# Context and x loads moved from the setup into layer 0, and top-k work spread over other engines

### Which function is being tuned?

```python
def _ln(x):
    m = x.mean(-1, keepdims=True)
    v = jnp.mean((x - m) ** 2, axis=-1, keepdims=True)
    return (x - m) * jax.lax.rsqrt(v + EPS)
...
mod = silu(cond) @ w_ada + b_ada          # 9 vectors here, 6 + 6 in layers 1 and 2
# self attention, windows of 64 tokens, rolled by 32, 16 heads of 8
h = _ln(x) * (1 + scale) + shift
x = x + gate * _self_attn(h, ...)
# cross attention on the 77 context rows
scores = jnp.einsum('bqhd,bkhd->bhqk', q, k) / sqrt(D)
top_s, top_i = jax.lax.top_k(scores, 16)
attn = softmax(top_s)
x = x + gate * (sum of attn times the chosen v) @ w_co + b_co
```

### Which lines change?

- Setup: all issues on SyncE; only the condition, the modulation, the first weights and x of groups 0 to 2; no context. A ScalarE table is loaded early, and the modulation is added in three operations instead of 21.
- Window attention: SyncE loads x of group i + 3 and context of group i + 2 within group i; VectorE takes the context's statistics, GpSimd its `rstd`.
- Top-k: SyncE loads the context again; TensorE transposes it raw and normalised, ScalarE normalises it and copies it out. The staging tile `ctxs` is gone. On ScalarE instead of GpSimd: the scaled maximum. On ScalarE instead of VectorE: the application of the layer norm. The output rows are copied out of PSUM by ScalarE, VectorE takes reciprocals of them, GpSimd multiplies.

```diff
 def setup_phase(nc, r, io):
...
-            act.dma_start(wmod[:, :], io["wmod"]).then_inc(wmod_in, 16)
-            act.dma_start(r.w[:, :], io["weights"]).then_inc(w_in, 16)
...
+            sp.dma_start(cond[:, :], io["cond"]).then_inc(s_cond, 16)
+            sp.dma_start(wmod[:, :], io["wmod"]).then_inc(s_wmod, 16)
+            sp.dma_start(r.bias[:, :], io["bias"]).then_inc(s_bias, 16)
+            load_x(sp, r, 0)
+            sp.dma_start(r.w[:, 0:first], io["weights"][:, 0:first]).then_inc(s_w0, 16)
...
+            load_x(sp, r, 1)
+            load_x(sp, r, 2)
+            sp.dma_start(r.w[:, first:at_rw], io["weights"][:, first:at_rw]).then_inc(r.w_in, 16)
+            sp.wait_ge(s_w0, 16)
...
+            nc.scalar.activation(scratch[:, :], r.neg_half[:, :], ACT.Silu).then_inc(s_warm, 1)
             act.wait_ge(cond_t, 1)
+            nc.scalar.activation(siluT[:, :], modps[:, 3, 0:B], ACT.Silu).then_inc(silu_c, 1)
...
+def load_x(engine, r, g):
+    engine.dma_start(r.x[0:T - SHIFT, G * g:G * g + G, :], r.x_v[SHIFT:T, G * g:G * g + G, :]
+                     ).then_inc(r.x_in[g % 4], 16)
+    engine.dma_start(r.x[T - SHIFT:T, G * g:G * g + G, :], r.x_v[0:SHIFT, G * g:G * g + G, :]
+                     ).then_inc(r.x_in[g % 4], 16)
 def attention_phase(nc, r, layer, kind):
...
+            def load_context(g):
+                if window:
+                    after(sp, s_cst, g - 1)
+                else:
+                    after(sp, s_rawT, g - 1)
+                    after(sp, s_cn, g - 1)
+                sp.dma_start(ctx_in[:, g % 2], r.ctx_v[:, G * g:G * g + G, :]).then_inc(s_cin[g % 2], 16)
...
             def body(i, par, first, units, pre, ln):          # SyncE
+                if window and i + 3 < NG:
+                    load_x(sp, r, i + 3)
+                if topk and ln:
+                    load_context(i + 2)
...
                 spread_keys(i + 1, 0, 1 - par, NS * i + NS // 2)
-                if cross and ln:
-                    stage_context(i + 2)
+                if window and ln:
+                    load_context(i + 2)
                 spread_keys(i + 1, 1, 1 - par, NS * i + NS)
...
+            def divide_rows(i, b):                            # GpSimd
+                m = G * i + b
+                if b % G == 0:
+                    after(pool, s_onps, i)
+                pool.wait_ge(s_rden, m + 1)
+                nc.gpsimd.tensor_tensor(on[:, b % G, :].rearrange("p (h d) -> p h d", d=D), orow[:, b % 2, :, 0:D],
+                                        rden[:, b % 2, :].rearrange("p (h a) -> p h a", a=1).broadcast_to([T, H, D]),
+                                        ALU.mult).then_inc(s_norm, 1)
...
+            def normalise_context(g):                         # ScalarE
...
+                for b in range(G):
+                    at = G * g + b
+                    last = nc.scalar.activation(ctx_n[:, b, :], ctx_in[:, g % 2, b, :], ACT.Identity,
+                                                scale=r.ctx_rstd[:, at:at + 1], bias=r.ctx_nmr[:, at:at + 1])
...
+            def ln_apply(g, bs=range(G)):                     # ScalarE, top-k
...
+                    last = nc.scalar.activation(xn[:, b:b + 1, :], r.x[:, bass.ds(G * g + b, 1), :], ACT.Identity,
+                                                scale=rstd[:, b:b + 1], bias=nmr[:, b:b + 1])
...
+            def rows_out(i, b):                               # ScalarE
...
+                nc.scalar.copy(orow[:, b % 2], r_ps[:, :].rearrange("p (h c) -> p h c", c=32)[:, :, 0:VM]
+                               ).then_inc(s_rows, 1)
...
                         n = NS * i + u
+                        act.wait_ge(s_top, n + 1)
+                        nc.scalar.activation(nmx[:, u % 2, :], top[:, u % 2, :, 0], ACT.Copy, scale=-SCALE
+                                             ).then_inc(s_dif, 1)
...
+                    if topk and ln and u == 12:
+                        normalise_context(i + 2)
+                    if topk and ln and u == 13:
+                        raw_out(i + 2)
+                    if topk and ln and u == 15:
+                        normalised_out(i + 2)
...
+                    if window and units and u in (0, 1):      # VectorE
+                        context_stats(i, (2 * u, 2 * u + 1))
+                    if window and units and u == 5:
+                        context_variance(i)
+                    if window and not first and u == 4:
+                        context_shift(i - 1)
...
+            def reciprocals(i, b):                            # VectorE, top-k
+                m = G * i + b
+                after(dve, s_norm, m - 1)
+                dve.wait_ge(s_rows, m + 1)
+                nc.vector.reciprocal(rden[:, b % 2, :], orow[:, b % 2, :, D]).then_inc(s_rden, 1)
...
+                    if topk and ln and u == 13:               # TensorE
+                        if first:
+                            pe.wait_ge(s_nrm, 2)
+                        transpose_context(i + 2)
+                    if topk and ln and u == 15:
+                        transpose_normalised(i + 2)
```

More of the change, by code:

```diff
@@ L124, in setup_phase @@
 def setup_phase(nc, r, io):
+    r.x_in = [nc.alloc_semaphore(f"x_in{k}") for k in range(4)]
+    r.w_in = nc.alloc_semaphore("w_in")
+    r.x_v, r.ctx_v = io["x"].rearrange("b t c -> t b c"), io["ctx"].rearrange("b s c -> s b c")
     with nc.cleanup_on_exit(), ExitStack() as ctx:
@@ L147, in setup_phase @@
[L147 to L150, removed]
+        s_cond, s_wmod, s_bias, s_rb, s_rw, s_w0 = (sem(n) for n in ("cond_in", "wmod_in", "bias_in", "rb_in", "rw_in", "w0_in"))
         ident_ready, const_ready, kbd_ready = sem("ident_ready"), sem("const_ready"), sem("kbd_ready")
@@ L152, in setup_phase @@
         cond_t, cond_c, silu_c = sem("cond_t"), sem("cond_c"), sem("silu_c")
-        mod_ps, mod_done, gb_done = sem("mod_ps"), sem("mod_done"), sem("gb_done")
-        raw_ps, raw_out, nrm_ps, nrm_out = sem("raw_ps"), sem("raw_out"), sem("nrm_ps"), sem("nrm_out")
-        st_done, mv_done, ve_done, rstd_done, xn_done = (sem(n) for n in ("st_done", "mv_done", "ve_done", "rstd_done", "xn_done"))
+        mod_ps, mod_bias, mod_done, gb_done = sem("mod_ps"), sem("mod_bias"), sem("mod_done"), sem("gb_done")
@@ L156, in setup_phase @@
+        s_warm = sem("warm")
         block = ctx.enter_context(nc.Block())
-        ctx_v = io["ctx"].rearrange("b s c -> s b c")
-        x_v = io["x"].rearrange("b t c -> t b c")
-        NA = 16
+        first = W_AT["q0"]
+        at_rw = W_AT["rw"] + 2 * E
         @block.sync
         def _(sp):
[L163 to L175, removed]
+            sp.dma_start(cond[:, :], io["cond"]).then_inc(s_cond, 16)
[3 more added lines that the diff above has]
+            sp.dma_start(r.w[:, 0:first], io["weights"][:, 0:first]).then_inc(s_w0, 16)
+            sp.dma_start(rb[:, :], io["router_b"].rearrange("(e a) -> e a", a=1)).then_inc(s_rb, 16)
+            sp.dma_start(r.w[:, at_rw:at_rw + E], io["weights"][:, at_rw:at_rw + E]).then_inc(s_rw, 16)
+            load_x(sp, r, 1)
+            load_x(sp, r, 2)
+            sp.dma_start(r.w[:, first:at_rw], io["weights"][:, first:at_rw]).then_inc(r.w_in, 16)
+            sp.wait_ge(s_w0, 16)
@@ L184, in _ @@
                                     ).then_inc(ident_ready, 1)
[L185 to L189, removed]
         @block.scalar
         def _(act):
-            act.dma_start(wmod[:, :], io["wmod"]).then_inc(wmod_in, 16)
-            act.dma_start(r.w[:, :], io["weights"]).then_inc(w_in, 16)
[L196 to L200, removed]
+            act.wait_ge(const_ready, 2)
+            nc.scalar.activation(scratch[:, :], r.neg_half[:, :], ACT.Silu).then_inc(s_warm, 1)
             act.wait_ge(cond_t, 1)
+            nc.scalar.activation(siluT[:, :], modps[:, 3, 0:B], ACT.Silu).then_inc(silu_c, 1)
             nc.scalar.copy(r.condT[:, :], modps[:, 3, 0:B]).then_inc(cond_c, 1)
[L203 to L211, removed]
         @block.vector
@@ L215, in _ @@
             nc.vector.memset(r.kbd[:, :, :], 0.0).then_inc(kbd_ready, 1)
[L216 to L250, removed]
@@ L251, in _ @@
-            dve.wait_ge(mod_done, 1)
+            dve.wait_ge(s_bias, 16)
+            for k in sorted(SC_A + [SC_C0] + SC_M):
+                nc.vector.tensor_scalar(r.bcol("mod", k), r.bcol("mod", k), 1.0, None, ALU.add).then_inc(mod_bias, 1)
+            dve.wait_ge(mod_bias, len(SC_A + [SC_C0] + SC_M))
+            for j in range(3):
+                n = min(8, 21 - 8 * j)
+                dve.wait_ge(mod_ps, j + 1)
+                nc.vector.tensor_tensor(
+                    r.mod[:, 8 * j:8 * j + n, :], modps[:, j, 0:n * B].rearrange("c (k b) -> c k b", b=B),
+                    r.bias[:, B_AT["mod"] + 8 * j:B_AT["mod"] + 8 * j + n].rearrange("c (k a) -> c k a", a=1)
+                    .broadcast_to([C, n, B]), ALU.add).then_inc(mod_done, 1)
@@ L252, in _ @@
+            dve.wait_ge(mod_done, 3)
```

(210 more changed lines are left out.)

17 lines of the change are left out of this document (3 added, 14 removed).

### What did one profiled run look like?

One profiled execution on the slowest core, in us unless ns is written; L12 is line 12 of the kernel. 1 busy time (PEld: TensorE's weight loads), 2 busy tenths in 40 slices (PEclk: granted clock), 3 DMA queues, 4 the chain that ended last, 5 costly groups with the idle time before them and its releaser, 6 DMA issues. The chain is left out here.

```text
span 3623.3 us, 94656 instructions
## 1 busy us (share of the span) xinstructions
PE 3124.1 (86%) x32127; PEld 2081.4 (57%) x32127; DVE 2815.1 (78%) x12664; ACT 2170.7 (60%) x5124; POOL 1200.7 (33%) x1534
## 2 busy tenths in 40 slices
PE   2999967777777769889999997889999998879999
PEld 2445534444444437656666665556666665558887
DVE  5677759999999978678887666968887765966665
ACT  1566645555555647557776565637776665646665
POOL 2000026666666656521112112531112211531221
PEclk9999978888889879989999898989999999979999
DMA  5000000000000000034444340024444431000000
GB/s 130 12 13 13 13 9 8 8 8 8 6 9 8 7 2 1 19 98 106 106 105 105 89 100 6 1 76 107 106 108 100 102 94 41 1 23 10 13 13 16
DMA packets 135427, 162.89 MB, mean 45 GB/s; under 512 B 40742, under 2 KB 85414, under 8 KB 134566
## 3 DMA queue, kind: packets, MB, share of 16 engines
q1 hardware_dynamic: 114182, 121.62, 13.5%
q0 software_dynamic: 12160, 26.04, 3.1%
q10 hardware_dynamic: 8608, 9.18, 1.0%
HBM read 13.81 MB, written 4.19 MB: 5 GB/s over the span
## 5 line engine op out<-in xcount | busy, mean ns | idle before, releaser
L1253 ACT ACTIVATE attn_pT<-attn_t 128x512 f32<-128x512 f32 (+1 forms) x1024 | 555.6, 596 | 333.9 <-PE attn_t L1510 333.8
L1370 DVE TENSOR_REDUCE attn_mx<-attn_s 128x4 f32<-128x512 f32 (+1 forms) x1024 | 549.7, 579 | 155.7 <-PE attn_s L1495 154.7
L636 ACT ACTIVATE topk_prob<-topk_s,topk_nmx 128x77 f32<-128x77 f32 x1024 | 248.3, 326 | 318.6 <-POOL topk_nmx L532 212.5
L1495 PEld LDWEIGHTS attn_s<-packed_keys,packed_queries 32*128 32x128 f32 x4096 | 280.7, 192 | 164.2 <-DVE attn_mx L1370 95.4
L1168 POOL DMA_DIRECT2D packed_queries<-attn_om x256 | 142.7, 558 | 655.7 <-ACT attn_om L1246 651.7
L1495 PE MATMUL attn_s<-packed_keys,packed_queries 32*128 32x128 f32 (+1 forms) x4096 | 346.0, 290 | 13.1 <-DVE attn_mx L1370 7.1
L1535 PE MATMUL attn_o<-attn_pT,attn_vp 128*18 128x128 f32 (+1 forms) x8192 | 331.0, 280 | 0.0
L538 POOL TENSOR_SCALAR topk_mask<-topk_work 128x308 f32<-128x308 f32 x256 | 252.9, 988 | 225.3 <-DVE topk_work L779 223.3
L927 PE MATMUL topk_t<-ident,topk_prob 128*77 128x128 f32 x1024 | 188.0, 314 | 136.7 <-POOL topk_prob L542 136.3
L1510 PE MATMUL attn_t<-packed_queries,packed_keys 32*128 32x128 f32 (+1 forms) x4096 | 302.8, 266 | 0.0
L927 PEld LDWEIGHTS topk_t<-ident,topk_prob 128*77 128x77 f32 x1024 | 140.8, 172 | 247.5 <-issue 141.1
(11 more groups left out here) (311 smaller groups left out, 7835.7 us busy)
## 6 DMA issues: line engine op xcount, KB each, us to landing
packed_queries<-attn_qT SPq DMA_DIRECT2D x720, 64.0 KB, 2.2
packed_keys<-attn_kT SPq DMA_DIRECT2D x384, 64.0 KB, 2.1
packed_queries<-attn_om POOLq DMA_DIRECT2D x256, 64.0 KB, 2.4
packed_queries<-zero_rows SPq DMA_DIRECT2D x120, 128.0 KB, 2.7
packed_keys<-attn_kT SPq DMA_DIRECT2D x384, 39.0 KB, 2.2
kbd<-window_kT SPq DMA_DIRECT2D x512, 8.0 KB
kbd<-topk_kT SPq DMA_DIRECT2D x512, 4.8 KB
weights<-in_weights ACTq DMA_DIRECT2D x1, 3524.5 KB, 14.5
```

The costliest lines, as they stand in the source:

```text
L636: last = nc.scalar.activation(prob[:, u % 4, h * keys:(h + 1) * keys], s_ps[:, u % 2, h * keys:(h + 1) * keys], ACT.Exp, scale=SCALE, bias ...
L1253: nc.scalar.activation(pT[0:keys, c % 2, h, :], t_ps[0:keys, h, :], ACT.Exp, scale=SCALE).then_inc(s_exp, 1)
L1370: nc.vector.tensor_reduce(mx[:, (c // 2) % 2, 2 * k + h, :], sc, AX.X, ALU.max).then_inc(s_max, 1)
L1495: last = nc.tensor.matmul(s_ps[:, h, k * KW:(k + 1) * KW], r.qp[32 * j:32 * j + 32, buf, k, b * T:(b + 1) * T], r.kp[32 * j:32 * j + 32, b ...
```

### What were the times without the change?

| | us |
|---|---|
| median of 3 runs | 3612.17 (3602.59 to 3619.89) |
| profiled execution, its own time | 3625.12 |
| its span | 3623.3 |
| PE busy | 3124.1 (86%) |
| DVE busy | 2815.1 (78%) |
| ACT busy | 2170.7 (60%) |
| POOL busy | 1200.7 (33%) |
| mean granted clock of TensorE | 0.929 |

### What did the forecast say?

Setup was taken as a serial run-up, the window stage as bound by TensorE and top-k by VectorE. From 3612 us, minus 57, plus 8 and minus 32 gave 3531 us, with 3500 to 3568 in 8 of 10 cases.

### What happened to the run time?

The kernel now needs 1.0% less time.

| | before | after |
|---|---|---|
| median of 4 runs | 3607.38 us (3602.32 to 3619.89) | 3572.03 us (3553.95 to 3579.98) |
| profiled execution | 3625.12 us, span 3623.3 | 3567.66 us, span 3565.9 |

The ratio after to before is 0.990, 95% interval 0.9874 to 0.9927: faster by 1.0%, 35 us, where 81 were forecast (from 3612, the median of three of the four runs before, to 3531). The time lies above the forecast range of 3500 to 3568 us.

The account below looks back on a forecast made before the run.

Parts of the forecast that it names:

- Setup, forecast -57 us: Setup before layer 0: without the context work, first window statistics at about 29 us instead of 86.66, minus 57 us.
- Window stage, forecast +8: Window stage: three more SyncE transfers per group, 1.9 us beside key issues filling 20.0 of about 23.4 us; plus 8.
- Top-k, forecast -32 us: Top-k stage: VectorE loses normalisation and division product, 38 of some 830 us; about 6 given back, so minus 32.
- VectorE's removed work, 38 us: Top-k: normalisation (8.0 us) and division product (5.8) leave VectorE, 13.8 of 300 us read, 38 over the stage.
- bursts in single units and the longer start: Top-k: allowance for short overloads within units and a longer stage start, giving back about 6 us of the gain.
- ScalarE's load in top-k, forecast 80 to 85%: Top-k: ScalarE, busy 87.87 of 150 us before, rises to 80 to 85% with maxima, rows and context work.
- The side of the forecast: Whole kernel: faster by over 0.5% with chance 0.93, within 0.5% with 0.05, slower with 0.02.
- The prediction's rival: Window: keys 4 us late in 15 groups (60); top-k ScalarE-bound, no gain; about 3615 us; no chance of its own given.

### Why was the prediction wrong?

The main cause of the missing gain is one wait in the top-k stage that the change itself put in. In the changed kernel each group's raw context transposes stand in TensorE's queue in unit 13 and write the PSUM bank that ScalarE's gate output reads, and ScalarE makes that output behind a new 1.65 us normalisation. In each of 13 groups TensorE stood for 2.0 or 2.7 us, the next scores stood behind it, and VectorE waited 2.6 to 3.2 us for them. With the transposes and their copy one unit later and nothing else changed, the span of top-k (first MAX8 to last MATCH_REPLACE8) fell from 831.3 to 793.0 us and the kernel took 3533.7 us instead of 3572.0. The Trainium skill, "PSUM — Partial Sum Buffer", section "Engine vs sequencer instructions", says that matmuls start and complete in program order; the trace agrees, with scores whose inputs were ready standing behind a 2.70 us wait.

Point by point:

- Setup, forecast -57 us: the mechanism was right, and the size 9 us too small (-65.6). The first window statistics came at 21.08 us, not at about 29.
- Window stage, forecast +8 for three more transfers in SyncE's queue: the size was near (+12.7), the mechanism wrong. In the steady groups the transfers cost 0.05 us a group (23.58 to 23.63 us); their issues took about 0.45 us each, not 0.624. Most of the loss was one wait of 13.59 us at the start, in which VectorE's context statistics waited for a load issued behind 32 key issues. With that load issued ahead of them the first group's output came 8.5 us sooner after the first scores, and the stage took 379.8 us instead of 387.0; the last 5 us against the 374.3 of before are not explained.
- Top-k, forecast -32 us: the step that failed. It took VectorE's removed work, 38 us, as gain, allowed 6 us for "bursts in single units and the longer start", and put the waits that the new context steps make at nothing more. Measured: +17.1 (814.2 to 831.3). VectorE did lose 35 us of work, but its idle time in the span rose from 22.8 to 74.4 us; with the transposes later it was 36.1. So of the 49 us between forecast and measurement in this stage, 38 are the wait told above. The context steps, with the moved maxima, norm and division put back on their old engines, cost 21 us (835.2 against 814.2). The moves gave 12 us when made alone in the kernel before (802.2), since VectorE's idle time rose by 22 us for the 34 us of work taken away, and 4 beside the context steps as they stood.
- ScalarE's load in top-k, forecast 80 to 85%: it was 70% (105.72 of 150 us), and not the trouble. With the transposes later it was busier, at 73%, and the kernel faster. The prediction looked at how full ScalarE would be and not at who waits in order behind which of its outputs.
- The side of the forecast, faster by over 0.5%, was right (1.0%). The forecast of 3531 us nearly meets the 3533.7 us of the kernel with the later transposes, but that is luck, by terms that offset each other: setup was better by 9 us, the window stage worse by 5, and top-k gained 21 instead of 32.

The prediction's rival was that long x and context transfers on SyncE make the keys late and that top-k, bound by ScalarE, gains nothing. The keys were not late: TensorE's matmuls waited for them for 4.4 us in all of the window stage before, and for 5.1 after. Top-k indeed gained nothing, but for the order of TensorE's queue and not for ScalarE's load.

Still open: why the moves alone lose 22 of their 34 us. The trace shows one place where GpSimd's division and `rstd` come ahead of the masked probabilities and TensorE waits 1.53 us for these, and another where TensorE waits for the last part of ScalarE's layer norm (1.17 us at the start of a group). Neither was taken away in a run.

### What carries over to other kernels?

Work that goes to a less busy engine is free only if nothing waits behind it in order. For each moved or added step, look for the consumers in an in-order queue, above all a TensorE instruction that waits for a PSUM bank with scores behind it, and put it after the point at which its input is surely there; a shift by one unit was worth 38 us here. When the busiest engine is relieved of some of its work, expect less than that until its waits have been read again: 34 us of work taken from VectorE and given to ScalarE and GpSimd, with nothing else changed, made the stage 12 us shorter. And order a queue at start-up by who needs what first.

### What did the runs show of the hardware that was not expected?

After each of the waits above TensorE was also slow. The stretches around the wait in the changed kernel in which TensorE stood for 2.70 us, from 705.8 to 708.5 us (us; then PE, PEld, DVE, ACT and POOL busy; the granted clock is the third number from the end):

```profile
705.00:707.00 2.00, 0.77 (x12) 0.32 (x10) 2.00 (x18) 1.89 (x8) 1.34 (x2) 1.00 0.00 0
707.00:709.00 2.00, 0.53 (x5) 0.56 (x6) 1.30 (x13) 1.91 (x6) 1.08 (x2) 0.92 0.00 0
709.00:711.00 2.00, 2.00 (x9) 1.56 (x8) 0.00 (x0) 1.56 (x6) 1.21 (x2) 0.50 0.04 8
711.00:713.00 2.00, 2.00 (x18) 1.24 (x17) 1.98 (x16) 0.69 (x2) 0.00 (x0) 0.72 0.01 4
```

TensorE was busy 0.77 and 0.53 of 2 us; then, when VectorE waited for the scores, it was granted 0.50, the lower level of 1.2 GHz, and the pair of score passes took 1.24 us, where pairs at the full clock took 0.68 to 0.79. It was so in all 13 groups from 500 to 1250 us: the first pair of score passes behind the wait took 1.23 or 1.24 us at the lower level. In nine of them the clock was full when the wait began, in four it had fallen before. So VectorE's wait holds the stand of TensorE and the slower passes behind it, and the 38 us that the later transposes won back hold both; no run separates them. Over 600 to 1200 us the mean granted clock was 0.83 in the changed kernel, 0.85 before and 0.87 with the transposes one unit later, which also did more work in that time than the changed kernel.
